# Local attention: order of the score products, width of the norm products, pairing of the products with values

## The edit

Three parts. The scores of a group are issued as all 128x128 blocks first and then all 64-row blocks, where they alternated before. The norms of q and k of one pair of heads are one product of 512 columns into 32 rows of the bank, where q had four products of 256 columns and k four that accumulate two by two; the norms of k then stand in 128 rows, and `pick` and ScalarE's two functions on them go by 128 rows (products of 64 rows each). The products with values are computed for two pairs at once in steps 4 and 6, ahead of the transposes of that step, where they were computed for one pair in each of the steps 3 to 6 behind the transposes; VectorE copies their results in the same steps, and the waits for v move from step 3 to step 4.

```diff
@@ layout
-        [("pick0", 128), ("pick1", 128), ("heads0", QN_ROWS), ("heads1", QN_ROWS), ("fv0", INNER), ("band", SW)],
+        [("pick0", 128), ("pick1", 128), ("heads", QN_ROWS), ("fv0", INNER), ("band", SW)],
@@ TensorE, f_norms
                     for p in range(FP):
-                        mm(t[QN_ROWS * p:QN_ROWS * p + QN_ROWS, 0:SEQ], wt("heads0"), squares[:, b, p, 0, :],
-                           start=True, stop=True)
-                    for j in range(2):
-                        for g in range(2):
-                            m = mm(t[QN_ROWS * g:QN_ROWS * g + QN_ROWS, SEQ:], wt(f"heads{j}"),
-                                   squares[:, b, 2 * g + j, 1, :], start=(j == 0), stop=(j == 1))
+                        m = mm(t[QN_ROWS * p:QN_ROWS * p + QN_ROWS, :], wt("heads"),
+                               squares[:, b, p, :, :].rearrange("p i t -> p (i t)"), start=True, stop=True)
...
-                        rows = slice(QN_ROWS * g, QN_ROWS * g + QN_ROWS)
+                        rows = slice(64 * g, 64 * g + 64)
@@ TensorE, f_scores
                 for j in range(2):
                     each(slice(0, 128), slice(0, 128), slice(0, 128), slice(0, 128), j)
-
+                for j in range(2):
                     each(slice(0, 64), slice(128, 192), slice(64, 192), slice(128, 256), j)
                     each(slice(64, 128), slice(192, 256), slice(128, 256), slice(128, 256), j)
@@ TensorE, f_att
                 if s < FP and s % 2 == 0:
                     f_scores(l, b, s // 2)
+                if s == 4:
+                    pe.wait_ge(S["f_v", b], (l + 1) * 2)
+                    pe.wait_ge(S["f_v2", b], (l + 1) * 2 * 16)
+                if 4 <= s and s % 2 == 0:
+                    f_pv(l, b, s - 4)
+                    f_pv(l, b, s - 3)
                 if 2 <= s < FP + 2:
                     f_transposes(l, b, s - 2)
-                if s == 3:
-                    pe.wait_ge(S["f_v", b], (l + 1) * 2)
-                    pe.wait_ge(S["f_v2", b], (l + 1) * 2 * 16)
-                if 3 <= s:
-                    f_pv(l, b, s - 3)
@@ ScalarE, f_norms
-                    K = norms[0:2 * QN_ROWS, b, SEQ:]
+                    K = norms[:, b, SEQ:]
...
-                    A(K, K, ACT.Exp, scale=-0.5, bias=HALF_SHIFT[0:2 * QN_ROWS, :]).then_inc(S["k_rnorm", b], 1)
+                    A(K, K, ACT.Exp, scale=-0.5, bias=HALF_SHIFT).then_inc(S["k_rnorm", b], 1)
@@ VectorE, f_att
-                if 3 <= s:
-                    dve.wait_ge(*bank_filled(("f_o", l, b, s - 3)))
-                    t = bank_to_read(("f_o", l, b, s - 3))
-                    dve.tensor_copy(OT[:, b, s - 3, :], t[:, 0:SEQ]).then_inc(S["f_oT", b], 1)
+                if 4 <= s and s % 2 == 0:
+                    for i in (s - 4, s - 3):
+                        dve.wait_ge(*bank_filled(("f_o", l, b, i)))
+                        t = bank_to_read(("f_o", l, b, i))
+                        dve.tensor_copy(OT[:, b, i, :], t[:, 0:SEQ]).then_inc(S["f_oT", b], 1)
```

More of the change, by code:

```diff
@@ L1770, in host_layout @@
     for j in range(2):
-        put(f"pick{j}", (r[:, None] % QN_ROWS == 2 * j + r[None, :] // 64) * -1.0)
-        put(f"heads{j}", (2 * j + r[:, None] // 64 == np.arange(QN_ROWS)[None, :]) * 1.0)
+        put(f"pick{j}", (r[:, None] % 64 == QN_ROWS * j + r[None, :] // 64) * -1.0)
+    put("heads", (r[:, None] // 64 == np.arange(QN_ROWS)[None, :]) * 1.0)
     gap0 = r[:, None] - r[None, :]
```

## The program it belongs to

```python
q, k, v = (to_heads(q), to_heads(k), to_heads(v))
q = l2norm(q) * qs
k = l2norm(k) * ksc
q, k = rotary_xpos(q, k)
o = local_attention(q, k, v)      # each window of 64 sees itself and the window before
o = o.transpose(0, 2, 1, 3).reshape(b, n, INNER)
x = x + o @ wo
...
def l2norm(t):
    return t / jnp.clip(jnp.linalg.norm(t, axis=-1, keepdims=True), 1e-12)
```

## Baseline

| | us |
|---|---|
| median of 3 executions | 206.45 (205.67 to 208.28) |
| profiled execution | 206.61 |
| span of its slowest core (core 3) | 204.8 |
| PE busy | 187.7 (92%) |
| DVE busy | 142.5 (70%) |
| ACT busy | 126.5 (62%) |
| POOL busy | 60.5 (30%) |
| L531, scores: PE busy, x192 | 13.4 |
| L484 and L488, norms: PE busy, x32 each | 2.6 and 4.1 |
| L563, L565, L567, products with values: PE busy, x64 each | 7.2, 4.7, 4.8 |

### One profiled run, no edit

The page is one execution under the profiler, slowest core; times in us unless marked ns, Lnnn a source line. Parts: engine busy times, 40 slices in busy tenths (PEclk is TensorE's granted clock), DMA queues, the critical chain, the costliest instruction groups (busy, mean ns, idle before and its releaser), DMA issues.

```text
span 204.8 us, 3980 instructions; the slowest of 8 cores (201.2 to 204.8 us)
## 1 busy us (share of the span) xinstructions
PE 187.7 (92%) x1392; PEld 119.4 (58%) x1392; DVE 142.5 (70%) x406; ACT 126.5 (62%) x294; POOL 60.5 (30%) x70
## 2 busy tenths in 40 slices
PE   6999999995989999999999988999998999997871
PEld 2585655664667766665555766856784544363440
DVE  2593997786247885989757655544566379999992
ACT  3247253489291297685449889465876684974681
POOL 2019341044060000234433264600000003778920
PEclk9999999997999999999999999999999999999997
DMA  6944239992000000212321100000000000000001
GB/s 121 300 175 178 102 79 243 297 306 60 0 3 3 3 0 3 104 51 104 111 96 32 26 3 2 3 0 3 0 0 0 0 0 0 3 5 0 0 0 51
DMA packets 5155, 12.65 MB, mean 62 GB/s; under 512 B 880, under 2 KB 1424, under 8 KB 4880
## 3 DMA queue, kind: packets, MB, share of 16 engines
q1 hardware_dynamic: 5136, 12.41, 20.0%
HBM read 6.87 MB, written 0.26 MB: 35 GB/s over the span
## 4 chain that ended last, share of the span: by engine, by line
PE 72%; DVE 14%; issue 5%; ACT 4%; POOL 3%; DMA 2%; SPq 0%; DVEq 0%; ACTq 0%; POOLq 0%
PE banks L531 6%; PE banks L618 5%; PE banks L451 4%; PE banks L432 4%; PE banks L695 4%; PE banks L591 4%; PE banks L710 3%; PE banks L811 3%; PE banks L671 3%; PE banks L548 3%; PE banks L473 3%; PE banks L516 3%; PE banks L474 3%; PE banks L563 2%; DVE heads L1551 2%
## 5 line engine op out<-in xcount | busy, mean ns | idle before, releaser
L1608 POOL TENSOR_TENSOR QK<-QK,swapped 128x512 f32<-128x512 f32 x16 | 20.2, 1270 | 56.1 <-DMA swapped<-sines 56.0
L1010 ACT ACTIVATE MS<-MS,fnm 128x128 f32<-128x128 f32 x64 | 24.9, 390 | 4.8 <-DVE fnm L1289 4.8
L1634 POOL TENSOR_TENSOR MS<-MS,frs 128x512 f32<-128x512 f32 x16 | 16.5, 1039 | 36.0 <-DVE frs L1295 35.9
L1289 DVE CUSTOM_DVE_ANT_0 MS<-banks,W,qn 128x128 f32<-128x128 f32 x64 | 18.3, 346 | 10.0 <-PE banks L531 10.0
L976 ACT ACTIVATE squares<-banks 128x512 f32<-128x512 f32 x16 | 9.6, 598 | 19.4 <-DVE sines L1258 19.4
L1372 DVE TENSOR_REDUCE nmax<-banks 128x4 f32<-128x1024 f32 x16 | 18.8, 1219 | 2.1 <-PE banks L671 2.0
L1077 ACT ACTIVATE PT<-banks 128x1024 f32<-128x1024 f32 x16 | 15.5, 1024 | 4.9 <-PE banks L695 4.9
L1021 ACT ACTIVATE PP<-banks 128x512 f32<-128x512 f32 x16 | 9.4, 589 | 11.5 <-PE banks L548 11.2
L1257 DVE TENSOR_TENSOR QK<-banks,rope 128x512 f32<-128x512 f32 x16 | 11.0, 687 | 6.6 <-PE banks L474 5.5
L1644 POOL TENSOR_TENSOR QK<-W,dt 128x512 f32<-128x512 f32 x3 | 3.1, 1047 | 39.3 <-ACT dt L1121 39.3
L451 PE MATMUL banks<-W 128*128 128x256 f32 x48 | 14.2, 418 | 0.4 <-DVE W L1209 0.4
(11 more groups left out here) (221 smaller groups left out, 422.6 us busy)
## 6 DMA issues: line engine op xcount, KB each, us to landing
swapped<-sines SPq DMA_DIRECT2D x32, 128.0 KB, 2.1
W<-w SPq DMA_DIRECT2D x1, 1562.0 KB, 18.3
W<-w SPq DMA_DIRECT2D x1, 1561.5 KB, 11.7
V<-V SPq DMA_DIRECT2D x8, 128.0 KB, 7.7
W<-w SPq DMA_DIRECT2D x1, 793.5 KB, 6.5
W<-w SPq DMA_DIRECT2D x1, 642.5 KB, 10.2
W<-w SPq DMA_DIRECT2D x1, 544.0 KB, 9.1
W<-w SPq DMA_DIRECT2D x2, 256.0 KB, 6.6
```

What stands on the lines that cost most here:

```text
L1010: m = A(P, P, ACT.Exp, scale=-1.0, bias=pair_rows(fnm, b, s)[:, i:i + 1], accum_out=pair_rows(fsum, b, s)[:, i:i + 1])
L1289: dve.tensor_tensor_reduce(pair(MS, b, s)[:, c], t[:, a:a + 128], wt("band")[:, i % 2 * 128:i % 2 * 128 + 128], qn[:, 2 * b + i % 2, h:h + ...
L1608: gp.tensor_tensor(QK[:, p, :, tokens(b)], QK[:, p, :, tokens(b)], swapped[:, b, k % NSIN, :, :], ALU.add)\
L1634: gp.tensor_tensor(P, P, pair_rows(frs, b, s - 1).unsqueeze(2).to_broadcast([128, 4, 128]), ALU.mult)\
```

## Measured

The kernel now needs 3.6% less time.

The kernel after takes 198.24 us (four executions, 198.19 to 198.24) against 206.06 us (four, 204.69 to 208.28) on the same chip: ratio 0.964, 95% interval 0.959 to 0.969, so 6.3 to 8.5 us less. The forecast was 202.0 us, within 198.8 to 205.6, so the kernel came out faster than the whole range. In some executions one die of the chip runs at a lower clock and takes longer, and ratios compare only executions without that.

The account below looks back on a forecast made before the run. The prediction took TensorE to set the end mostly. It summed 5.2 us saved on TensorE and up to 2 us of wait, counted on about 60% of these 7 us, and forecast 202.0 us, range 198.8 to 205.6.

Parts of the forecast that it names:

- Norms, forecast 1.5 us: Norms of one batch and layer, 1.42 us: as eight passes of 512 columns they save 0.3 to 0.45 us, four times.
- Scores, forecast 2.6 us: Scores of a pair of pairs, 1.60 us: two stretches of one tile shape fewer, 0.16 us each, eight times.
- Products with values two by two, forecast 1.1 us by the pairing: Products with values, 0.62 us each on TensorE: joining two by two saves 0.14 us, eight times.
- The wait for v, forecast up to 2 us: 2.22 us ahead of the first product with values, taken for V's DMA copy: one step later, up to 2 us goes.
- Of these 7 us I count on about 60%: Discount on all savings: the chain also runs through GpSimd's normalisation, 1.05 us at a time, where TensorE will wait.
- The other side, four stages waiting 2 us each for the later products: Attention: later joined products hold transposed probabilities, two banks and copies longer; four stages waiting 2 us each give 210 us.

## Review

### Why the time fell by more than was forecast

**The main cause.** The kernel before had TensorE wait 0.6 to 2.9 us (by core) for a DMA copy of v that stood behind 4 MB of weights, and on two cores run at half clock behind it. The change moved the first product with values past that wait. That is what the gain hangs on: with that one product put back into its old place and everything else of the change kept, the kernel took 206.13 us, 1.000 of the kernel before, and its trace had waits up to 4.05 us and the half clock on all eight cores. Moving that product alone brought 3.2 us (1.3 to 5.1), and loading the weights behind the copies, with TensorE untouched, 2.9 us (1.7 to 4.1). The rest of the gain is shorter work on TensorE, most of which comes through once the wait is gone. On core 0, whose clock stayed full and which became 7.5 us shorter, the parts are by the stages of the kernels with one part each: wait 2.9 us, scores 2.2, norms 1.8, the part on the products beyond the wait 0.6.

**Norms, forecast 1.5 us: right, a little small.** Each of the four became 0.99 to 1.00 us from 1.42 us. On core 0 that is 0.94 us up to the scores of layer 1, 0.09 us in its attention, 0.41 us between the layers' attentions and 0.36 us in the attention of layer 2: 1.8 us.

**Scores, forecast 2.6 us: right on TensorE, 2.2 us in time.** TensorE saves 0.36 us in each of eight groups, 2.9 us. With the order of the scores alone changed, the attention of layer 2 fell by all of its four groups, 1.45 us, but that of layer 1, without the wait for v, by only 0.7 us; there the waits for GpSimd grew from 1.0 to 1.5 us.

**Products with values two by two, forecast 1.1 us by the pairing: wrong.** TensorE does save 0.19 us each pair, but the time gained nothing. Against the kernel with the first product merely moved, the pairing lengthened the attention of layer 1 by 0.27 us and shortened that of layer 2 by 0.20 us, with new waits for VectorE of 0.2, 0.2 and 0.5 us. The 0.6 us that the part on the products gives beyond the wait comes from the move: it shortened the attention of layer 1 by about 1 us more than the wait, 0.75 us of it a shorter wait for GpSimd, and lengthened that of layer 2 by 0.4 us. The forecast had no term for this.

**The wait for v, forecast up to 2 us: right in cause and place, short in size.** It was 2.9 us on core 0, and the forecast took core 3's 2.22 us without the half clock right behind it. That clock cost 24.07 - 22.63 = 1.4 us on core 3 from its first product with values to the MLP, and core 3 was the slowest core of that execution. That the copy would have landed a step later was right on seven cores; on core 4 0.52 us of wait were left.

**The step that failed: "Of these 7 us I count on about 60%".** It held that TensorE would wait for GpSimd for some 40% of what it saved, and it took that share off the wait for v too. On core 0 TensorE's busy time fell by 5.9 us (185.8 to 179.9) and the wait for v by 2.9 us, 8.8 us together, and the core became 7.5 us shorter: 1.3 us were lost, 15%. The mechanism exists, as the scores of layer 1 show, but over the whole kernel TensorE's waits for GpSimd in the two attentions came to 2.3 us before and 2.3 us after, since the part on the products took away about what the shorter scores added. What is new are four waits for VectorE and ScalarE, 1.1 us in all. The rows behind the discount showed one instance of 1.05 us. Without it the forecast's own sum, 7.2 us off 206.45 us, is 199.3 us, where 198.24 us was measured; the half clock, which stood in no term, goes the same way.

**The other side, four stages waiting 2 us each for the later products: did not come.** The longest new wait of the kind was 0.5 us, and the move alone lengthened the attention of layer 2 by 0.4 us.

### What to carry to other kernels

A wait that ends at a nearly fixed time, such as a DMA landing, can swallow what is saved ahead of it, and with the clock behind it can take more than it gives; look for it first, and move the consumer or the transfer, before making the work ahead of it shorter. If the engine is full in a stage and the waits there are few and short, count its savings part by part, and put a discount only on a part behind which the trace shows a wait for another engine, in the size of that wait. Where the metric is the slowest core, look at all the cores: the wait and the clock behind it differ from core to core, and the worst one is the time.

### What was not expected of the hardware

The half clock behind a wait did not follow the length of the wait alone. In the kernel before, waits of 2.22 and 2.55 us were followed by it (cores 3 and 5), and waits of 2.64, 2.87 and 2.88 us were not (cores 4, 6 and 0). With the norms alone changed, 2.52 us was and 2.41 us was not; with the scores alone, 2.55 us was not. What decides was not tested.
